# A feed-forward stage as a chain of chunks, with the down products of all weight groups added up in PSUM

**Trace summary.** The page is one execution under the profiler, slowest core; times in us unless marked ns, Lnnn a source line. Parts: engine busy times, 40 slices in busy tenths (PEclk is TensorE's granted clock), DMA queues, the critical chain, the costliest instruction groups (busy, mean ns, idle before and its releaser), DMA issues.

```text
span 788.8 us, 10975 instructions
## 1 busy us (share of the span) xinstructions
PE 657.6 (83%) x3760; PEld 563.7 (71%) x3760; DVE 580.1 (74%) x1131; ACT 394.0 (50%) x666; POOL 165.4 (21%) x139
## 2 busy tenths in 40 slices
PE   0005797988899699968799999999998989999994
PEld 0004676876787478846689887889887978889993
DVE  8967686899975997399567997798577665656652
ACT  4446566654653465333465543675354534455540
POOL 0326224338603730530133000000310000000000
PEclk9999799989999899989999999999999999999998
DMA  7943058476479947999999954577777535566501
GB/s 254 315 171 114 1 180 329 134 145 159 138 259 275 204 145 261 279 221 320 382 299 348 312 171 147 183 274 245 268 254 240 187 91 187 177 213 213 187 2 57
DMA packets 117771, 164.39 MB, mean 208 GB/s; under 512 B 8274, under 2 KB 88274, under 8 KB 117716
## 3 DMA queue, kind: packets, MB, share of 16 engines
q1 hardware_dynamic: 107988, 136.41, 51.2%
q0 software_dynamic: 9728, 27.30, 15.4%
HBM read 136.39 MB, written 27.30 MB: 208 GB/s over the span
## 4 chain that ended last, share of the span: by engine, by line
PE 45%; DVE 18%; DMA 9%; issue 6%; ACT 4%; SPq 1%; POOL 0%; POOLq 0%; ACTq 0%; DVEq 0%
PE ps L740 18%; PE ps L722 17%; PE ps L997 6%; DMA fw<-in_L_ffn_W_dram 3%; DVE bn L245 3%; DVE ps L247 3%; DMA layer_rows<-y 3%; DMA x<-layer_rows,index 3%; PE ps L946 2%; DVE diag L321 1%; PE ps L300 1%; DVE fw_lo L573 1%; ACT fw_hi L686 1%; DVE hT_lo L976 1%; DVE y L1015 1%
## 5 line engine op out<-in xcount | busy, mean ns | idle before, releaser
L740 PE MATMUL ps<-fxT_hi,fw_hi 128*128 128x256 f32 x512 | 146.1, 285 | 5.7 <-ACT hid L692 3.2
L740 PE MATMUL ps<-fxT_lo,fw_hi 128*128 128x256 f32 x512 | 145.5, 284 | 0.0
L740 PE MATMUL ps<-fxT_hi,fw_lo 128*128 128x256 f32 x512 | 145.4, 284 | 0.0
L686 ACT ACTIVATE fw_hi<-fw 128x1024 fp32r<-128x1024 f32 x64 | 67.1, 1049 | 130.8 <-PE ps L722 124.3
L722 PE MATMUL ps<-fw_hi,hid_hi 128*128 128x512 f32 x256 | 104.0, 406 | 5.6 <-DVE fx L648 4.5
L997 PE MATMUL ps<-w_hi,hT_hi 128*128 128x512 f32 x256 | 105.2, 411 | 0.0
L740 PEld LDWEIGHTS ps<-fxT_hi,fw_hi 128*128 128x128 f32 x512 | 98.6, 193 | 7.0 <-DVE fw_lo L573 4.3
L722 PE MATMUL ps<-fw_lo,hid_hi 128*128 128x512 f32 x256 | 103.0, 402 | 0.0
L997 PE MATMUL ps<-w_lo,hT_hi 128*128 128x512 f32 x256 | 102.6, 401 | 0.0
L997 PE MATMUL ps<-w_hi,hT_lo 128*128 128x512 f32 x256 | 102.6, 401 | 0.0
L722 PE MATMUL ps<-fw_hi,hid_lo 128*128 128x512 f32 x256 | 101.9, 398 | 0.0
(11 more groups left out here) (224 smaller groups left out, 1258.4 us busy)
## 6 DMA issues: line engine op xcount, KB each, us to landing
fw<-in_L_ffn_W_dram SPq DMA_DIRECT2D x128, 512.0 KB, 4.7
xa<-in_x_dram SPq DMA_DIRECT2D x32, 512.0 KB, 5.5
x<-in_x_dram SPq DMA_DIRECT2D x8, 2048.0 KB, 11.0
out_dram<-x SPq DMA_DIRECT2D x32, 512.0 KB, 5.9
layer_rows<-y SPq DMA_DIRECT2D x16, 512.0 KB, 6.0
x<-in_L_xattn_W_dram SPq DMA_DIRECT2D x8, 512.0 KB, 7.5
cs<-in_ctx_dram SPq DMA_DIRECT2D x16, 256.0 KB, 3.3
y<-in_L_xattn_W_dram SPq DMA_DIRECT2D x2, 512.0 KB, 8.4
```

The lines of the kernel that those rows point to most:

```text
L686: e.activation(w2s[0][:, j], w2[:, j], ACT.Copy).then_inc(w2_hi, 1)
L740: ins = e.matmul(ps[:, j % 2, at], w1s[w][:, j % 2, kk], fxT[x][:, kk, at], start=(kk == 0 and i == 0), stop=(kk == KD - 1 and i == 2))
```

**Timings so far.**

| | before |
|---|---|
| median of three runs | 791.11 us (790.01 to 794.02) |
| profiled execution, its time | 790.71 us |
| its span in the profile | 788.8 us |
| mean granted TensorE clock | 0.963 |
| TensorE matmul busy | 657.6 us (83% of the span) |
| VectorE busy | 580.1 us (74%) |
| ScalarE busy | 394.0 us (50%) |
| HBM traffic | 208 GB/s over the span |

**Task.**

```python
logits = (x @ Wr + br)[..., 0]                # x: (4, 1024, 1024) after layer norm
weights, idx = top_k(logits, 128)             # 128 tokens of each of the 4 graphs
fx = take(x, sorted idx)                      # 4 x 128 tokens of 1024
h = gelu(fx @ W1 + b1)                        # up:   1024 -> 4096
out_l = h @ W2 + b2                           # down: 4096 -> 1024
x = x.at[tokens].add(softmax(weights) * out_l)
```

**Patch.** The four down blocks of a half each have a PSUM bank of their own (banks 2 to 5), in which the products of all 32 chunks add up; VectorE no longer adds a block to SBUF in each pass. The first half is read out once with the bias, at chunk 33, and the second half goes from PSUM straight into the output rows, with the token weight. TensorE now makes the up product of chunk n and then the down products of chunk n - 2. ScalarE and VectorE handle the hidden values of a chunk first, then the up weights of chunk n + 2, then the down weights of chunk n, and these wait for chunk n - 3's down product, not for a whole pass. The work beside the chain is placed by chunk numbers, and its PSUM tiles move to banks 6 and 7. In the diff, "..." marks what is left out.

```diff
+    ACC = 2
+    BLOCKS = 2 * FIRST
+    EVAC, LISTS, SHARES, ROWS = NF + 1, NF - 3, NF, NF + 4
+
+    def downs(n):
+        return n * BLOCKS
...
-            if beside and isinstance(p, int):
-                beside(e, p)
+                if beside and isinstance(p, int):
+                    beside(e, p * FG + j)
...
-            e.wait_ge(row_made, b + 1)
+            e.wait_ge(row_made, 2 * (b + 1))
...
+    def dve_evac(e):
+
+        e.wait_ge(bias_in, 16)
+        e.wait_ge(fx_turned, 2 * FIRST)
+        for r, (b, h) in enumerate(blocks_of(0)):
+            e.wait_ge(down_made, downs(NF - 1) + r + 1)
+            e.tensor_tensor(acc[:, b, h * HALF:(h + 1) * HALF], b2[:, h * HALF:(h + 1) * HALF], ps[:, ACC + r],
+                            ALU.add).then_inc(added, 1)
+
+    def dve_rows(e, b):
+
+        e.wait_ge(added, BLOCKS)
+        e.wait_ge(rows_in[b], 16)
+        e.scalar_tensor_tensor(out=rows[:, b], in0=acc[:, b], scalar=s.weight[:, b:b + 1], in1=rows[:, b],
+                               op0=ALU.mult, op1=ALU.add).then_inc(row_made, 2)
+
+    def dve_rows_bias(e, b):
+
+        e.wait_ge(bias_in, 16)
+        e.wait_ge(rows_in[b], 16)
+        done(e.scalar_tensor_tensor(out=rows[:, b], in0=b2[:], scalar=s.weight[:, b:b + 1], in1=rows[:, b],
+                                    op0=ALU.mult, op1=ALU.add))
+
+    def dve_end(e):
+
+        for r, (b, h) in enumerate(blocks_of(PASSES - 1)):
+            at = slice(h * HALF, (h + 1) * HALF)
+            e.wait_ge(down_made, downs(2 * NF - 1) + r + 1)
+            e.scalar_tensor_tensor(out=rows[:, b, at], in0=ps[:, ACC + r], scalar=s.weight[:, b:b + 1],
+                                   in1=rows[:, b, at], op0=ALU.mult, op1=ALU.add).then_inc(row_made, 1)
...
             e.wait_ge(w2_hi, n + 1)
             if not (isinstance(p, int) and p == 0):
-                e.wait_ge(down_made, downs(p))
+                e.wait_ge(down_made, downs(n - FG + 1))
             e.tensor_tensor(w2s[1][:, j], w2[:, j], w2s[0][:, j].bitcast(F32), ALU.subtract).then_inc(w2_lo, 1)
 
         def turn(p):
             first, at = isinstance(p, int) and p == 0, columns_of(p)
-            full = isinstance(p, int) and p == NGRP - 1
+            last = isinstance(p, int) and p == PASSES - 1
             for j in range(FG):
                 n = p * FG + j
-                w2_low(n, j, p)
-
-                if j < FG - 2:
-                    w1_low(e, n + 2, j + 2, False)
                 e.wait_ge(hid_hi, n + 1)
                 if not first:
-                    e.wait_ge(down_made, downs(p))
+                    e.wait_ge(down_made, downs(n - FG + 1))
                 e.tensor_tensor(hids[1][:, j, at], hid[:, j % 2, at], hids[0][:, j, at].bitcast(F32),
                                 ALU.subtract).then_inc(hid_lo, 1)
-                if full and j == 0:
+                if not (last and j >= 2):
+                    w1_low(e, n + 2, (j + 2) % FG, False)
+                w2_low(n, j, p)
+                if not isinstance(p, int):
+                    continue
+                if n == LISTS:
                     dve_lists(e)
-                if full and j == 1:
+                if n == LISTS + 1:
                     dve_top(e)
-                if full and j == 2:
+                if n == LISTS + 2:
                     dve_share(e)
-                if full and j == 3:
+                if n == SHARES:
                     dve_weight(e)
-                if beside and isinstance(p, int):
-                    beside(e, p, j)
-            if not first and not (isinstance(p, int) and p == PASSES - 1):
-                for j in range(2):
-                    w1_low(e, (p + 1) * FG + j, j, False)
-            for r, (b, h) in enumerate(blocks_of(p)):
-                if first and r >= 2:
-                    w1_low(e, FG + r - 2, r - 2, False)
-                e.wait_ge(down_made, downs(p) + r + 1)
-                part = acc[:, b, h * HALF:(h + 1) * HALF]
-                if isinstance(p, int) and p in (0, NGRP):
-                    if r == 0:
-                        e.wait_ge(bias_in, 16)
-                        e.wait_ge(fx_turned, 2 * FIRST if first else 2 * B)
-                    e.tensor_tensor(part, b2[:, h * HALF:(h + 1) * HALF], ps[:, 2 + r % 2], ALU.add).then_inc(added, 1)
-                else:
-                    e.wait_ge(added, downs(p))
-                    e.tensor_tensor(part, part, ps[:, 2 + r % 2], ALU.add).then_inc(added, 1)
-                if h and isinstance(p, int) and p in (NGRP - 1, PASSES - 1):
-                    e.wait_ge(added, downs(p) + r + 1)
-                    e.wait_ge(rows_in[b], 16)
-
-                    e.scalar_tensor_tensor(out=rows[:, b], in0=acc[:, b], scalar=s.weight[:, b:b + 1],
-                                           in1=rows[:, b], op0=ALU.mult, op1=ALU.add).then_inc(row_made, 1)
-                if beside and isinstance(p, int):
-                    beside(e, p, FG + r)
+                if n == EVAC:
+                    dve_evac(e)
+                if n in (ROWS, ROWS + 1):
+                    dve_rows(e, n - ROWS)
+                if n in (ROWS + 2, ROWS + 3):
+                    dve_rows_bias(e, n - ROWS)
+                if beside:
+                    beside(e, n)
 
         passes(e, turn)
+        dve_end(e)
...
-                e.wait_ge(w2_in[j], (p + 1) * 16)
-                if not first:
-                    e.wait_ge(down_made, downs(p))
-                e.activation(w2s[0][:, j], w2[:, j], ACT.Copy).then_inc(w2_hi, 1)
-                if j < FG - 2:
-                    w1_high(e, p, j + 2)
                 e.wait_ge(up_made, n + 1)
                 if not (first and j < 2):
                     e.wait_ge(hid_lo, n - 1)
                 e.activation(hid[:, j % 2, at], ps[:, j % 2, at], ACT.Gelu, bias=b1c(p, j)).then_inc(gelu, 1)
                 e.wait_ge(gelu, n + 1)
+                if not first:
+                    e.wait_ge(down_made, downs(n - FG + 1))
                 e.activation(hids[0][:, j, at], hid[:, j % 2, at], ACT.Copy).then_inc(hid_hi, 1)
-                if isinstance(p, int) and p == NGRP - 1 and j == 2:
+                if j < 2:
+                    w1_high(e, p, j + 2)
+                elif not last:
+                    w1_high(e, p + 1, j - 2)
+                e.wait_ge(w2_in[j], (p + 1) * 16)
+                e.activation(w2s[0][:, j], w2[:, j], ACT.Copy).then_inc(w2_hi, 1)
...
-        def down(p, r, b, h, js):
-            for j in js:
-                if r < 2:
-                    e.wait_ge(w2_lo, p * FG + j + 1)
-                    e.wait_ge(hid_lo, p * FG + j + 1)
-                for n, (w, x) in enumerate(PARTS):
-                    ins = e.matmul(ps[:, 2 + r % 2], hids[w][:, j, b * P:(b + 1) * P],
+        def down(p, j):
+
+            m = p * FG + j
+            starts = isinstance(p, int) and p % NGRP == 0 and j == 0
+            stops = isinstance(p, int) and p % NGRP == NGRP - 1 and j == FG - 1
+            e.wait_ge(w2_lo, m + 1)
+            e.wait_ge(hid_lo, m + 1)
+            for r, (b, h) in enumerate(blocks_of(p)):
+                if starts and p:
+                    e.wait_ge(added, r + 1)
+                for i, (w, x) in enumerate(PARTS):
+                    ins = e.matmul(ps[:, ACC + r], hids[w][:, j, b * P:(b + 1) * P],
                                    w2s[x][:, j, h * HALF:(h + 1) * HALF],
-                                   start=(j == 0 and n == 0), stop=(j == FG - 1 and n == 2))
-            if j == FG - 1:
+                                   start=(starts and i == 0), stop=(stops and i == 2))
                 ins.then_inc(down_made, 1)
 
         def turn(p):
             first, at = isinstance(p, int) and p == 0, columns_of(p)
-            full = isinstance(p, int) and p == NGRP - 1
             for j in range(FG):
                 n = p * FG + j
...
+                if j >= 2:
+                    down(p, j - 2)
+                elif not first:
+                    down(p - 1, j + 2)
...
-            blocks = blocks_of(p)
-            for r in range(2):
-                if not first:
-                    e.wait_ge(added, downs(p) + r - 1)
-                b, h = blocks[r]
-                down(p, r, b, h, range(FG - 1 - r))
-            for r in range(2):
-                b, h = blocks[r]
-                down(p, r, b, h, range(FG - 1 - r, FG))
-                if beside and isinstance(p, int):
-                    beside(e, p, FG + r)
...
         passes(e, turn)
+        for j in range(2, FG):
+            down(PASSES - 1, j)
...
+            e.wait_ge(y_out[0], B * (CT // 2 * 16))
+            TILES_AT = (7, 8, 9, 10, 12, 13, 14, 15)
+            LAST_RANKS_AT = (18, 18, 19, 19, 20, 20, 21, 21)
...
+                        s.dve_tile(e, B - 1, t)
+                if n == 11:
                     s.dve_norm(e, B - 1, 0)
```

(169 more changed lines are left out.)

**Estimate beforehand.** TensorE was taken to bound the stage; most of 12 us from stops, up to 4 us at the start and 1.3 us at the end, 17 us at most, less 8 us of new stops, net 9 us: 782 us, range 774 to 790.

**Outcome.** Change in run time: -1.2%.

The changed kernel takes 782.98 us (median of four runs, 779.9 to 783.21), the kernel before in the same rounds 791.68 us. The ratio is 0.9877, with a 95% interval of 0.9842 to 0.9911: 1.2% faster.

What follows compares the result with a forecast made beforehand.

Steps and rivals of the forecast that it cites:

- Adds gone, stops at the ends of passes gone: Ends of passes on TensorE: removing 56 VectorE adds removes the stops where a PSUM bank waits; most of 12 us gained.
- the 7 us supposed: TensorE's stage: some 7 us of the 19.2 us over full-speed need estimated as small routing matmuls, which stay.
- Slow clock as part of the price: TensorE after stops at ends of passes: slower clock counted together with those stops in some 12 us.
- Up to 4 us at the start: Third up product at the stage's start: hidden values handled first, no longer behind a down weight's landing, give up to 4 us.
- 8 us of new stops from the routing work in VectorE's queue: Between chunks of 5.7 us: normalisations and verdict, chains of small VectorE steps, estimated to cost 8 us of new stops.
- 1.3 us at the end: Behind the last add: the full-width 1.30 us step goes, the last block needing one step of about 0.7 us; 1.3 us gained.
- The strongest way to the other side: Stage's weight loads come too late for the chain: ten TensorE stops of 1.5 us, about 797 us; chance of slower 0.10.

**Why the prediction was right, and where its steps were not.**

**The main cause** is that VectorE's adds at the ends of passes are gone: with the adds alone taken out of the kernel before, in the old order of the products, the time fell from 791.14 to 780.25 us (ratio 0.9862, interval 0.9811 to 0.9913), as far as with the whole change (0.9877). TensorE's stage shrank from 391.5 to 381.2 us by that, by 6.8 us of idle time and 3.5 us of busy time. Of the idle time 5.6 us are three waits for an add; of the busy time some 1.6 us are the slow clock behind the longest of them (granted clock 0.61 for 4.1 us, an estimate). The rest is not put down to single causes. The new order adds a gain of its own, and the change gives it back: it issues a 2 MB load earlier, ahead of weights that TensorE needs.

Step by step:

- *Adds gone, stops at the ends of passes gone.* This was the main step, and it held, though the trace lists only three such stops in sixteen passes, where VectorE came late from routing work or the bound. But its sum was mis-sized. The prediction took 772.4 us for the end of TensorE's work, from a chain that had passed to VectorE there; VectorE's own timeline has two more adds that wait for TensorE, the last at 778.0 us. So TensorE lost 24.8 us against an even flow of products, not 19.2. The small matmuls of the routing add up to 6.4 us of that (pieces of the changed kernel's chain that ended last), near the 7 us supposed, which leaves some 18 us to be had rather than 12. Taking the adds out alone won 10.3 us of the stage, where the prediction had put most of 12 us.
- *Slow clock as part of the price.* The prediction counted it with the stops, and it was there, as the smaller part. Before, TensorE ran at a granted clock of 0.50 to 0.61 in three stretches of 3.3 to 4.1 us, which cost 4.8 us by an estimate from these clocks; only one of them stood behind a stop for an add, the others behind the 3.2 us stop near the start and behind routing work. The changed kernel has one such stretch, behind its new stop, at 1.8 us. From 450 us on its granted clock is 1.00 in every stretch.
- *Up to 4 us at the start.* The step failed. The stop of 3.2 us before the third up product, where the hidden values stood behind a late down weight, did shrink, to 1.7 us, now behind the split of an up weight. But the change moved the 2 MB load of x from behind the weights of chunk 7 to behind those of chunk 4, and the next up weight came 20.4 us after its issue. TensorE stood for 7.7 us, and its next up chunk took 4.76 us for 2.86. With the load alone moved back, the same weight was in use 8.1 us after its issue, this stop was gone, and the changed kernel took 775.65 us.
- *8 us of new stops from the routing work in VectorE's queue.* The step failed: the kernel before had 3.7 us of stops behind such work, the changed kernel has 0.2 us. With only the adds taken out, in the old order, 2.7 us of them stayed, though VectorE was as little busy (234.9 us in the stage, 235.8 us in the changed kernel). With the adds put back into the chain order, and the load of x late, 2.6 us of stops behind adds and 2.6 us behind a normalisation were there. Neither part alone took these stops away; and with the load alone moved back in the changed kernel 1.7 us behind a normalisation came up again. A loss of about 8 us came from what the prediction had not counted: the 7.7 us stop behind the early load and 1.9 us of slow products after it, and moving that load back saved 7.3 us. That the forecast of 782 us fell within 1 us of the measured 782.98 us is luck in this part.
- *1.3 us at the end.* From TensorE's last product to the start of the last store the change saves 1.2 us (2.3 to 1.1 us), but the span's tail shrank by 0.6 us only: the last two stores are now issued 1.4 us apart instead of 5.6, and land after 4.2 us instead of 3.8 in the median.
- *The strongest way to the other side.* Weight loads that come too late for the chain did occur, once with 7.7 us instead of ten times with 1.5 us, and for a reason that the prediction does not name: another load was put ahead of them.

The weight behind the large load is a matter of order. The Trainium skill, on the page DMA: Bandwidth & Descriptors (section Queues, rings and completion order), says that each DMA engine takes a queue's descriptors in ring order. The traces agree: the weight issued half a microsecond behind the 2 MB load took 20.4 us to be of use and the same weight 8.1 us with the load alone moved back, while the DMA engines stayed as busy (1.03 and 1.02 of 16 engines' time).

The order of ups and downs by itself was worth 0.76%: with the adds put back and the load of x late the kernel took 784.27 us (ratio 0.9924, interval 0.9895 to 0.9952). With the load early, as the change has it, the same kernel showed no gain (0.9981, interval 0.9948 to 1.0014). That the order gains by spreading the splits over more time is argued, not shown.

**What to carry to other kernels.**

Let products of several passes add up in PSUM where banks are free: what is won is not the adds' own time on an engine that has room, but the stops where that engine comes to an add late from other work (three here, 5.6 us), and the slow clock that can follow. When a chain is re-ordered, look at every large load that shares the queue with its inputs: moved by three chunks, one cost about as much as the new order gained. And where a chain of waits leaves an engine, look at who still waits for that engine before taking the place for the end of its work.

**What was not expected of the hardware.**

A stop can cost more than its length. TensorE's timeline of the kernel before, with down products of 512 columns behind a stop that ended at 637.2 us (start us, us, instruction):

```profile
639.99 0.63 PE L722 MATMUL ps<-fw_hi,hid_lo 128*128 128x512 f32 x1
640.41 0.63 PE L722 MATMUL ps<-fw_hi,hid_hi 128*128 128x512 f32 x1
640.84 0.63 PE L722 MATMUL ps<-fw_lo,hid_hi 128*128 128x512 f32 x1
```

They start 0.42 to 0.43 us apart; 12 in 2.80 us, as at full clock, is 0.23 us. The Trainium skill's page TensorE: Matmul & The Clock Gate (section "Wait — 56ns, not 53.3ns?") gives 426.7 ns from start to start for 512 columns at 1.2 GHz, and the trace agrees. The granted clock from 637.2 to 641.3 us is 0.61, the lower of the two levels for most of that time, which by an estimate from it cost 1.6 us behind a stop of 2.8 us. Not every stop had this price: behind the stops for an add of 1.7 us (ended at 484.15 us) and 1.1 us (ended at 608.14 us) the granted clock stayed at 1.00.
